# Rotation of Q and K taken two tiles behind the projection that makes them

**Profiler page.** One profiled execution on the slowest core, in us unless ns is written; L12 is line 12 of the kernel. 1 busy time (PEld: TensorE's weight loads), 2 busy tenths in 40 slices (PEclk: granted clock), 3 DMA queues, 4 the chain that ended last, 5 costly groups with the idle time before them and its releaser, 6 DMA issues.

```text
span 3354.6 us, 30266 instructions; the slowest of 8 cores (3330.1 to 3354.6 us)
## 1 busy us (share of the span) xinstructions
PE 2230.5 (66%) x9976; PEld 831.7 (25%) x9976; DVE 960.1 (29%) x1529; ACT 965.5 (29%) x1373; POOL 488.7 (15%) x575
## 2 busy tenths in 40 slices
PE   2344343443564898699699599447777863777787
PEld 1111121111223344244244244111112110111212
DVE  2322222223234344244244144112212121331212
ACT  2112121221221000100200200045575733557585
POOL 0232323323341000000000000021111101111110
PEclk9677776767785899799799799757888875788888
DMA  3115324321111550650732733422201025202100
GB/s 102 48 40 89 73 57 85 69 73 48 41 47 30 98 89 10 116 93 8 125 61 41 121 55 51 145 57 63 63 1 51 0 74 103 63 13 51 51 1 26
DMA packets 380486, 203.95 MB, mean 61 GB/s; under 512 B 342944, under 2 KB 351136, under 8 KB 379824
## 3 DMA queue, kind: packets, MB, share of 16 engines
q1 hardware_dynamic: 365552, 134.37, 19.9%
q0 software_dynamic: 14784, 67.66, 8.0%
HBM read 84.28 MB, written 67.37 MB: 45 GB/s over the span
## 4 chain that ended last, share of the span: by engine, by line
PE 54%; ACT 11%; POOL 11%; issue 7%; SPq 6%; DVE 5%; DMA 5%; POOLq 0%; DVEq 0%; ACTq 0%
PE PA L657 13%; PE PB L657 13%; ACT AR L841 7%; SPq L237 6%; PE PV L760 5%; PE PA L413 4%; POOL AR L852 4%; PE PA L886 4%; PE PC L413 4%; PE PB L413 3%; DMA AR<-x_c 3%; PE PA L831 2%; PE PB L831 2%; ACT AR L770 1%; DVE m L293 1%
## 5 line engine op out<-in xcount | busy, mean ns | idle before, releaser
L657 PE MATMUL PA<-AR 128*128 128x512 f16 x2048 | 472.7, 385 | 24.5 <-DMA AR<-we 24.5
L760 PE MATMUL PV<-AR 128*128 128x512 f16 (+6 forms) x1280 | 419.4, 419 | 66.8 <-POOL AR L852 66.6
L657 PE MATMUL PB<-AR 128*128 128x512 f16 x2048 | 462.9, 379 | 0.0
L356 PE MATMUL PV<-idn,AR 128*128 128x128 f16 x256 | 49.2, 254 | 521.4 <-DVE AR L367 499.0
L841 ACT ACTIVATE AR<-PA 128x1024 f16<-128x1024 f32 x320 | 303.1, 947 | 248.3 <-PE PA L831 246.1
L831 PE MATMUL PA<-AR 64*128 64x512 f16 x640 | 149.8, 459 | 287.9 <-ACT AR L841 141.5
L667 DVE SCALAR_TENSOR_TENSOR AR<-PA,wm,AR 128x512 f32<-128x512 f32 x256 | 192.1, 750 | 419.9 <-PE PA L657 222.3
L841 ACT ACTIVATE AR<-PB 128x1024 f16<-128x1024 f32 (+1 forms) x320 | 276.5, 864 | 91.8 <-PE PB L831 90.5
L852 POOL TENSOR_TENSOR AR<-AR,tri 128x256 f16<-128x256 f16 x256 | 170.7, 667 | 816.2 <-ACT AR L841 792.5
L657 PEld LDWEIGHTS PA<-AR 128*128 128x128 f16 x2048 | 202.7, 99 | 274.3 <-issue 39.1
L667 DVE SCALAR_TENSOR_TENSOR AR<-PB,wm,AR 128x512 f32<-128x512 f32 x256 | 192.1, 750 | 249.3 <-PE PB L657 230.8
(11 more groups left out here) (99 smaller groups left out, 1958.0 us busy)
## 6 DMA issues: line engine op xcount, KB each, us to landing
we<-we POOLq DMA_DIRECT2D x8, 2048.0 KB, 19.4
out_c<-AR SPq DMA_DIRECT2D x8, 2048.0 KB, 8.9
v_sp<-AR POOLq DMA_DIRECT2D x32, 264.0 KB, 2.9
AR<-v_sp POOLq DMA_DIRECT2D x2, 4224.0 KB, 24.6
AR<-x_c POOLq DMA_DIRECT2D x32, 256.0 KB, 3.2
q_sp<-AR SPq DMA_DIRECT2D x32, 256.0 KB, 2.1
k_sp<-AR POOLq DMA_DIRECT2D x32, 256.0 KB, 2.5
g_sp<-AR SPq DMA_DIRECT2D x32, 256.0 KB, 2.0
```

The lines of the kernel that those rows point to most:

```text
L356: W("tensor", lambda e, q=q, c=c, bp=bp: e.transpose(tp16[bp][:, :], xcn16[q][:, c * 128:(c + 1) * 128], idn[:, :]), waits=[("eV", tok[("x ...
L657: sl=slots[ib], half=half: e.matmul(PG[:, 512 * ib:512 * ib + 512], lhs, sl[:, c * D + half * 512: c * D + (half + 1) * 512], start=(c == ...
L760: nkc=nkc, p2=p2, mw=mw: e.matmul(PV2[0:mw, 512 * p2 + w0:512 * p2 + 512], v_sb[:, kc * VF + h * VW:kc * VF + h * VW + mw], expb3[sbk][:, ...
```

**Timings so far.**

| | before |
|---|---|
| median time | 3383.27 us (two runs: 3352.78 and 3413.77) |
| the profiled execution | 3356.11 us, its span 3354.6 us |
| TensorE matmuls busy | 2230.5 us, 66% of the span |
| VectorE busy | 960.1 us, 29% |
| ScalarE busy | 965.5 us, 29% |
| GpSimd busy | 488.7 us, 15% |
| granted TensorE clock, mean | 0.802 of full speed |
| of 450 to 650 us: TensorE, VectorE, ScalarE, GpSimd busy | 82.3, 56.1, 38.8, 57.7 us of 200; clock 0.70 |

**Reference program.**

```python
xn = _layernorm(x, axis=-1)                      # x: 16 x 2048 x 1024, fp16
Q = (xn @ qw), K = (xn @ kw), V = (xn @ vw)      # 16 heads of 64
r1 = x1 * cos - x2 * sin                         # rope of Q and of K, on
r2 = x1 * sin + x2 * cos                         # the even and odd columns
weights = softmax(mask(Q @ K.T / sqrt(1024)))
s = merge(weights @ V) @ ow
gate_logits = xt @ Wg.T                          # top 2 of 8, softmax
g = silu(sum over the two experts of w * (xt @ We.T + be))
return x + s * g
```

**Patch.**

`p1_tile` is split in two. `p1a` keeps the loads of the cosines and sines, the projection, its evictions and the V store; `p1b` has the rotations and the stores of Q and K. `p1b` of a tile is emitted two iterations after `p1a` of the same tile, and within an iteration ahead of `p1a`. The buffers between the halves (`cosb`, `qt_st`, `kt_st`) become four instead of two, with two more semaphores; later offsets in the arena move by 4096 or 8192 bytes (2048 for the layer norm's buffers), and the arena grows by 4096 bytes a partition.

```diff
-        cosb = [c16(AR2, 49152, 1024), c16(AR2, 51200, 1024)]
-        qt_st = [c16(AR2, 57344, 1024), c16(AR2, 59392, 1024)]
-        kt_st = [c16(AR2, 61440, 1024), c16(AR2, 63488, 1024)]
+        cosb = [c16(AR2, 49152 + 2048 * i, 1024) for i in range(4)]
+        qt_st = [c16(AR2, 57344 + 2048 * i, 1024) for i in range(4)]
+        kt_st = [c16(AR2, 65536 + 2048 * i, 1024) for i in range(4)]
...
-        def p1_tile(gt):
+        def p1a(gt):
...
+            tok[("pjevt", gt)] = C["eA"]
+            dma("gpsimd", v_sp[s, t * 128:(t + 1) * 128, :],
+                vt_st[p][:, :], sv,
+                waits=[("eA", C["eA"]), ("eV", tok.get(("vones", p), 0))])
+
+        def p1b(gt):
+            s, t = gt // NTS, gt % NTS
+            p = gt % 2
+            q4 = gt % 4
+            pjev = tok[("pjevt", gt)]
+            csr = tok[("csr", gt)]
+            scs = SCS[q4]
...
             dma("gpsimd", k_sp[s, t * 128:(t + 1) * 128, :],
                 kr_st[p][:, :], sk_, waits=[("eP", ropek)])
-            dma("gpsimd", v_sp[s, t * 128:(t + 1) * 128, :],
-                vt_st[p][:, :], sv,
-                waits=[("eA", pjev), ("eV", tok.get(("vones", p), 0))])
-
-        for it in range(NT + 6):
+
+        for it in range(NT + 8):
...
-            if it >= 6:
-                p1_tile(it - 6)
+            if it >= 8:
+                p1b(it - 8)
+            if 6 <= it < NT + 6:
+                p1a(it - 6)
```

More of the change, by code:

```diff
@@ L136, in build_nc @@
         AR1 = sbt("AR1", [128, 65536], U8)
-        AR2 = sbt("AR2", [128, 111616], U8)
+        AR2 = sbt("AR2", [128, 115712], U8)
         def c16(ar, off, cols):
@@ L148, in build_nc @@
         attnT = c16(AR1, 49152, 8192)
[L150 to L154, removed]
+        xst = [c16(AR2, 92672 + 2048 * i, 1024) for i in range(4)]
+        xcn16 = [c16(AR2, 100864 + 2048 * i, 1024) for i in range(4)]
+        sqd16 = c16(AR2, 109056, 1024)
+        lgall = c32(AR2, 111104, 256)
+        l2a = c32(AR2, 112128, 256)
         qwS = c16(AR2, 0, 8192)
@@ L157, in build_nc @@
         vwS = c16(AR2, 32768, 8192)
-        cosb = [c16(AR2, 49152, 1024), c16(AR2, 51200, 1024)]
-        qt_st = [c16(AR2, 57344, 1024), c16(AR2, 59392, 1024)]
-        kt_st = [c16(AR2, 61440, 1024), c16(AR2, 63488, 1024)]
[L161 to L165, removed]
+        cosb = [c16(AR2, 49152 + 2048 * i, 1024) for i in range(4)]
+        qt_st = [c16(AR2, 57344 + 2048 * i, 1024) for i in range(4)]
+        kt_st = [c16(AR2, 65536 + 2048 * i, 1024) for i in range(4)]
+        vt_st = [c16(AR2, 73728, VF), c16(AR2, 76032, VF)]
+        qr_st = [c16(AR2, 78336, 1024), c16(AR2, 80384, 1024)]
+        kr_st = [c16(AR2, 82432, 1024), c16(AR2, 84480, 1024)]
+        rt = [c16(AR2, 86528 + 1024 * i, 512) for i in range(4)]
+        pt = [c16(AR2, 90624 + 1024 * i, 512) for i in range(2)]
         weT = [c16(AR2, 16384 * i, 8192) for i in range(4)]
@@ L226, in build_nc @@
                "sxnT", "scst",
-               "scsA", "scsB", "sw3", "sqsA", "sqsB", "sksA", "sksB",
+               "scsA", "scsB", "scsC", "scsD", "sw3", "sqsA", "sqsB", "sksA", "sksB",
                "svsA", "svsB", "swe", "sweA", "sweB", "sbe", "sgsA", "sgsB",
@@ L374, in ln_s6 @@
             tok[("xnTa", t)] = C["eA"]
-        def p1_tile(gt):
+        SCS = ("scsA", "scsB", "scsC", "scsD")
+        def p1a(gt):
             s, t = gt // NTS, gt % NTS
             p = gt % 2
[L380 to L384, removed]
+            q4 = gt % 4
+            scs = SCS[q4]
+            dma("sync", cosb[q4][:, 0:512], cos_h[t * 128:(t + 1) * 128, :],
+                scs, waits=[("eV", tok.get(("ropeqt", gt - 4), 0)),
+                            ("eP", tok.get(("ropekt", gt - 4), 0))])
+            dma("sync", cosb[q4][:, 512:1024],
                 sin_h[t * 128:(t + 1) * 128, :], scs)
-            csr = C[scs]
+            tok[("csr", gt)] = C[scs]
             sv = "svsA" if p == 0 else "svsB"
@@ L418, in p1_tile @@
                 PVg = PC6 if grp == 0 else PC7
-                W("scalar", lambda e, p=p, grp=grp, PG=PG: e.copy(
-                    qt_st[p][:, 512 * grp:512 * grp + 512],
+                W("scalar", lambda e, q4=q4, grp=grp, PG=PG: e.copy(
+                    qt_st[q4][:, 512 * grp:512 * grp + 512],
                     PG[:, 0:512]),
[L422 to L425, removed]
+                  waits=[("eT", mm),
+                         ("eV", tok.get(("ropeqt", gt - 4), 0)),
+                         ("eP", tok.get(("ropekt", gt - 4), 0))], inc="eA")
+                W("scalar", lambda e, q4=q4, grp=grp, PG=PG: e.copy(
+                    kt_st[q4][:, 512 * grp:512 * grp + 512],
                     PG[:, 512:1024]), inc="eA")
-                W("scalar", lambda e, p=p, vv=vv, grp=grp, PVg=PVg: e.copy(
+                W("scalar", lambda e, vv=vv, grp=grp, PVg=PVg: e.copy(
                     vv[:, 8 * grp:8 * grp + 8, 0:64],
@@ L437, in p1_tile @@
                 tok[("vones", p)] = C["eV"]
[L438 to L444, removed]
+            tok[("pjevt", gt)] = C["eA"]
[5 more added lines that the diff above has]
+            p = gt % 2
+            q4 = gt % 4
+            pjev = tok[("pjevt", gt)]
+            csr = tok[("csr", gt)]
+            scs = SCS[q4]
+            qe = qr_st[p].rearrange("q (h two i) -> q h two i", two=2, i=32)
+            se_ = qt_st[q4].rearrange("q (h two i) -> q h two i", two=2, i=32)
+            cs_ = cosb[q4][:, 0:512].rearrange("q (h i) -> q h i", h=NH)
+            sn_ = cosb[q4][:, 512:1024].rearrange("q (h i) -> q h i", h=NH)
             rh = lambda a: a.rearrange("q (h i) -> q h i", h=NH)
@@ L450, in p1_tile @@
                      ("eT", wgT_tp),
-                     ("eV", tok.get(("rtfree", p), 0))], inc="eV")
+                     ("eV", tok.get(("ropeqt", gt - 1), 0))], inc="eV")
             W("vector", lambda e, se_=se_, sn_=sn_: e.tensor_mul(
@@ L465, in p1_tile @@
             ropeq = C["eV"]
[L466 to L471, removed]
+            tok[("ropeqt", gt)] = ropeq
+            ke = kr_st[p].rearrange("q (h two i) -> q h two i", two=2, i=32)
+            ks_ = kt_st[q4].rearrange("q (h two i) -> q h two i", two=2, i=32)
             sk_ = "sksA" if p == 0 else "sksB"
@@ L476, in p1_tile @@
                      ("eT", wgT_tp),
-                     ("eP", tok.get(("ptfree", p), 0))], inc="eP")
+                     ("eP", tok.get(("ropekt", gt - 1), 0))], inc="eP")
             W("gpsimd", lambda e, ks_=ks_, sn_=sn_: e.tensor_mul(
@@ L493, in p1_tile @@
             ropek = C["eP"]
-            tok[("ropek", p)] = ropek
-            tok[("ptfree", p)] = ropek
+            tok[("ropekt", gt)] = ropek
             dma("sync", q_sp[s, t * 128:(t + 1) * 128, :],
```

**Predicted.** No engine was full in the first stage; a loop of waits through the in-order GpSimd and VectorE queues set its period. 230 plus 45 us, 275 off 3356 to 3383, some 10 back: 3090 us, range 3040 to 3140.

**After the run.** Faster: a run takes 7.6% less time than it did.

| | before | after |
|---|---|---|
| undisturbed runs | 3350.59 us and up | 3098.57 to 3118.41 us |
| ratio, after to before | | 0.9242, 95% interval 0.9208 to 0.9277 |
| the profiled execution; its span | 3356.11; 3354.6 us | 3106.60; 3105.1 us |
| TensorE busy | 2230.5 us, 66% | 2238.5 us, 72% |
| VectorE busy | 960.1 us, 29% | 877.0 us, 28% |

The medians over all runs (3358.1 us before, 3231.57 us after) hold runs in which the cores of one die ran at a lower clock, 6 of 12 after the change; the ratio, and every time called undisturbed, leave them out.

The account below looks back on a forecast made before the run.

Parts of the forecast that it names:

- The last tiles: Last six tiles, which load no x: TensorE's 7.93 us wait for VectorE's Q rotation goes, about 45 us.
- The period: First stage, some 25 tiles with an x load behind them: V store 9.2 us earlier, 31.1 to about 22 us, 230 us.
- shorter pauses would spare matmuls at the slow clock: First stage, TensorE: shorter pauses may save some matmuls at the slow clock; no separate size given.
- Returned costs: First stage: expert-weight copies meeting more x loads, and GpSimd's rotation running beside the evictions, some 10 us back.
- The way to no gain: First stage held at slow clock: 288 us cost over 32 tiles, about 3375 us; chance 0.03 for within 2%.

**Why the prediction was right.**

**The main cause.** The kernel became 7.6% faster because the load of the next x tile no longer stands behind the K rotation in GpSimd's queue, and the transposes' evictions no longer behind the Q rotation in VectorE's. Before, TensorE paused in each tile until the rotation of the tile just projected was done, though it needed nothing of it. From the last eviction to the V store and the x load behind it took 9.65 us before and 0.54 us after; over the stage TensorE's idle time ahead of its transposes fell from 521.4 to 260.6 us; the next stage, the gate, began at 755.8 us in place of 1006.6. With the K rotation alone made late the gate began at 838.7 us, with the Q rotation alone at 967.3 us. With both rotations left in place and only the x load issued one iteration earlier it began at 806.0 us, which is 200.6 us earlier and close to the 202.1 us that VectorE had waited for x.

The Trainium skill, "PSUM — Partial Sum Buffer", section "Engine vs sequencer instructions", says that the queues of ScalarE, VectorE and GpSimd are strict FIFO; these runs agree, since an instruction whose data was ready waited behind one whose data was not, and moving the ready one ahead gave the time.

**Two queues, one pause.** The parts do not add up: 167.9 us for K and 39.3 us for Q make 207.2, and both together gave 250.8. The two rotations ran side by side and joined at the reduction of x. K's branch (rotation, stores, load of x) was the longer one. With it gone the reduction waits for the Q rotation instead (VectorE waited 2.8 us for x with K alone late). Over the 25 tiles that have an x load behind them K alone took off 172.0 us, Q alone added 2.8 us, and both took off 208.5 us: 39 us, or 1.6 us a tile, come only with both. The last tiles, where no x is loaded, are Q's alone: 43.3 us less with Q late, 3.9 us more with K late, 42.9 us less with both.

**The period: right mechanism, a saving 0.9 us too large.** The prediction took one period of 31.1 us, subtracted 9.2 us and had about 22; over 25 tiles that was 230 us. Read from TensorE's timeline, first matmul of one projection to the first of the next, the mean over these 25 tiles was 32.1 us before and 23.8 us after, 8.3 us less, 208.5 us in all. Two things were off:
- The period that was read was one with a short x load of 3.09 us. In the chain of waits 8 of 25 loads took over 4.5 us before, and 6 of 25 after. So both levels, before and after, were set 1 us too low.
- The pause between projections shrank as forecast, from 19.70 to 10.64 us (9.1 us; forecast 9.2). But the projection itself grew from 12.41 to 13.12 us. The prediction hoped that shorter pauses would spare matmuls at the slow clock. They spared none: after the 8.28 us pause the matmuls followed one another at 0.43 us (the lower level, 1.2 GHz) as after the 17.05 us pause before, and there were more of them, 9.1 of 48 where there were 7.7. That is 0.3 us of the growth.

The other 0.4 us has another origin, and none of the prediction's terms covers it. On six of the eight cores (in pairs: 0 and 1, 2 and 3, 4 and 5), seven tiles in a row show matmuls 0.263 us apart, between the two levels, with a granted clock of 0.81 in the part of the projection that elsewhere has 1.00. On the slowest core this went from 97 to 254 us. These rows of the timeline after, two matmuls each, are in such a stretch, at the lower level, and at the upper level:

```profile
166.31 0.70 PE L416 MATMUL PA<-AR 128*128 128x512 f16 x2
...
521.42 1.06 PE L416 MATMUL PA<-AR 128*128 128x512 f16 x2
...
732.53 0.61 PE L416 MATMUL PA<-AR 128*128 128x512 f16 x2
```

About 250 matmuls at 0.04 us more are 10 us. No core shows such a stretch in the profile of the kernel before or of the four experiments, not even in the densest one, so it isn't shown that the change brings it. What set it off stays open.

**The last tiles: the number right, in part by luck.** The prediction booked a pause of 7.93 us in each of six tiles, about 45 us. From the 26th projection, the first with no x load behind it, to the gate took 136.9 us before and 94.0 after, 42.9 us less. But there are five such pauses and not six. The time between two projections fell from 9.78 to 2.89 us there, which gives 34.5 us; the other 8.5 us came from the projections, all of whose matmuls ran at the upper level (2.4 GHz) once the pause was 0.42 us (0.22 us apart, 10.79 us a projection for 12.0 to 13.1 before), which the sum for these tiles did not have.

**Returned costs: not seen where expected.** The prediction booked 10 us for expert-weight copies meeting more x loads and for GpSimd's rotation beside the evictions. The mean x load was 4.0 us before and 3.9 us after, and VectorE's evictions took 221 ns before and 222 ns after. What came back was the clock: 0.71 us a tile over 25 tiles, 18 us, less the 8.5 us of the last ones, so 9.4 us over the stage. That it is near the 10 us booked is a coincidence.

**The way to no gain: did not happen.** It had the denser stage held at the slow clock, some 20 of 24 pairs of matmuls in every tile, 288 us. The granted clock in 260 to 660 us rose from 0.71 to 0.78, and in the last tiles it was 0.96; 9.1 of 48 matmuls a tile were at the lower level.

So the sum was 230 and 45 us less 10, 265 us off, where the stage gave 250.8. The saving in the period fell short by 21.5 us, of which the 10 booked cover a part; all that came back is inside the measured terms. The forecast was 3090 us, the undisturbed runs took 3098.57 to 3118.41.

**What to carry to other kernels.**

When every engine's queue is in order, look for loads and evictions of the next tile that stand behind work on the last one, and ask of each row of the loop whether the next tile needs it. A late consumer and an early load are two ways to open the same loop: here late consumers gave 251 us, an early load alone 201 us, and both 478 us. Each alone leaves the next limit standing: with late rotations alone that was the x load, with an early load alone the Q rotation on VectorE. Size such a change by the mean of the period over many tiles and not by one, count the tiles in which the pause really occurs, and check in the waits that the pause of the busiest engine shrinks; a wait that grows on another engine (VectorE's for x doubled) is no sign of loss.

**What was not expected of the hardware.**

- Pauses of 8.0 to 10.7 us (kernel after) left 9.1 of 48 matmuls a tile at the lower clock, pauses of 16.9 to 20.0 us (kernel before) 7.7, and pauses of 9.8 to 10.8 us (kernel before with x loaded earlier) 7.6: halving the pause spared none. A pause of 0.42 us with only short ones around it cost hardly any. Removing most of the pauses took the mean projection from 13.12 us (kernel after) to 11.25 us (the same with x loaded earlier).
- TensorE's granted clock stood at 0.81 for some 90 us of matmuls on six of eight cores in the profile after the change, and in no other profile, as told above. In that same execution all eight cores were at 1.00 from 1000 to 1030 us, busy without a break with the experts' matmuls, so a dense load on all cores alone doesn't explain it.
- VectorE's half-tile multiplies of the Q rotation took about 1.37 us each beside GpSimd's rotation, and 0.42 us once GpSimd had finished its own. Summed over the stage the Q rotation took 195.6 us before and 108.6 after, which is where VectorE's 83 us of busy time went (the scaling of x took 6.1 us more), and the GpSimd operations shortened from 1.40 to 1.17 us (the first of each rotation). The Trainium skill, "SBUF — State Buffer", section "Who interferes with whom", has a VectorE instruction with two SBUF inputs contend with a GpSimd instruction that reads SBUF; the trace agrees. The scaling of x, which has one tile as input, was slowed as well (0.49 us alone, 2.30 us beside GpSimd with both rotations late and x loaded earlier). None of this set the time: that kernel had the slow rows again and was the fastest.
- The load of the sines took 2.4 us in the median before the change. With K late alone the median was 3.4 us, and one load took 19.2 us when it went out 4.4 us behind a copy of expert weights. In the kernel after no engine waited for it; with K late alone it held up the Q rotation in eight tiles, and with Q late alone the K rotation in three, there by up to 5.6 us. Here the rotation begins about 1.6 us behind the last eviction, whose row ended at 432.01 (K late alone):

```profile
433.63 2.61 DVE L460 TENSOR_TENSOR AR<-AR 128x512 f16<-128x512 f16 x1 [14.80 <-DMA AR<-c_sin]
```
